# Softplus a step later, expert transfers ahead of C, and B ahead of more front fills in a two-layer scan kernel

**Profiler page.** The page is one execution under the profiler, slowest core; times in us unless marked ns, Lnnn a source line. Parts: engine busy times, 40 slices in busy tenths (PEclk is TensorE's granted clock), DMA queues, the critical chain, the costliest instruction groups (busy, mean ns, idle before and its releaser), DMA issues.

```text
span 2436.0 us, 34256 instructions
## 1 busy us (share of the span) xinstructions
PE 1972.3 (81%) x10936; PEld 1424.6 (58%) x10936; DVE 2062.5 (85%) x1900; ACT 1529.8 (63%) x3026; POOL 1667.3 (68%) x804
## 2 busy tenths in 40 slices
PE   6687888878787888868698897888979879798785
PEld 3355655555564655545465675656766667566564
DVE  3398989989898989989898888888888888888894
ACT  4657574656656564656658576585766857667553
POOL 0457676766757676777867777776777766777764
PEclk8887998889898998889699898997979989799796
DMA  1344443444443443434566666666666666566662
GB/s 43 103 130 129 141 132 131 147 132 139 125 144 122 146 132 127 151 130 139 162 204 203 192 216 186 199 205 195 200 194 207 200 192 201 187 201 203 204 218 94
DMA packets 189113, 396.18 MB, mean 163 GB/s; under 512 B 20800, under 2 KB 105088, under 8 KB 188928
## 3 DMA queue, kind: packets, MB, share of 16 engines
q1 hardware_dynamic: 182880, 384.63, 49.9%
q0 software_dynamic: 4096, 8.40, 1.1%
q10 hardware_dynamic: 1952, 0.87, 0.1%
HBM read 370.36 MB, written 23.46 MB: 162 GB/s over the span
## 4 chain that ended last, share of the span: by engine, by line
PE 34%; issue 24%; DVE 16%; POOL 15%; ACT 7%; DMA 3%; SPq 0%; POOLq 0%; ACTq 0%; DVEq 0%
POOL weighted L942 8%; PE y_ps L894 7%; DVE hs L935 6%; DVE b_ps L927 6%; PE side_ps L494 5%; PE b_ps L876 4%; PE side_ps L391 3%; DMA block_x<-sorted_x 3%; PE side_ps L381 2%; PE side_ps L539 2%; PE side_ps L526 2%; POOL sp_t L980 1%; POOL sorted_x L434 1%; PE side_ps L547 1%; ACT decay L910 1%
## 5 line engine op out<-in xcount | busy, mean ns | idle before, releaser
L942 POOL TENSOR_TENSOR weighted<-hs,c_sb 128x1024 f32<-128x1024 f32 x512 | 1210.6, 2368 | 628.9 <-DVE hs L935 529.9
L935 DVE TENSOR_TENSOR_SCAN hs<-decay,b_ps 128x1024 f32<-128x1024 f32 x512 | 1168.8, 2283 | 22.3
L927 DVE TENSOR_TENSOR b_ps<-u,b_ps 128x1024 f32<-128x1024 f32 x512 | 620.4, 1212 | 154.3 <-PE b_ps L876 146.4
L894 PE MATMUL y_ps<-ident,weighted 128*128 128x128 f32 x4096 | 613.7, 299 | 8.6 <-POOL weighted L942 7.4
L910 ACT ACTIVATE decay<-dt,A 128x1024 f32<-128x1024 f32 x512 | 585.6, 1144 | 39.4 <-DVE hs L935 38.8
L894 PEld LDWEIGHTS y_ps<-ident,weighted 128*128 128x128 f32 x4096 | 546.0, 157 | 103.4 <-issue 36.4
L876 PE MATMUL b_ps<-parts,spread 96*128 96x512 bf16 x1024 | 342.3, 419 | 184.0 <-DVE hs L935 181.5
L876 PEld LDWEIGHTS b_ps<-parts,spread 96*128 96x128 bf16 x1024 | 88.8, 104 | 323.3 <-DVE hs L935 223.0
L494 PE MATMUL side_ps<-xnT,conv_mm 128*128 128x512 f32 x512 | 241.2, 615 | 0.8 <-ACT xl L606 0.8
L606 ACT ACTIVATE xl<-side_ps,conv_b 128x512 f32<-128x512 f32 x64 | 44.0, 688 | 187.0 <-PE side_ps L494 187.0
L494 PEld LDWEIGHTS side_ps<-xnT,conv_mm 128*128 128x128 f32 x512 | 97.4, 198 | 105.2 <-issue 99.6
(11 more groups left out here) (171 smaller groups left out, 2870.9 us busy)
## 6 DMA issues: line engine op xcount, KB each, us to landing
c_sb<-c_rows SPq DMA_DIRECT2D x512, 512.0 KB, 3.8
expert<-in_experts SPq DMA_DIRECT2D x120, 578.0 KB, 4.8
block_x<-sorted_x SPq DMA_DIRECT2D x120, 64.0 KB, 3.5
sorted_y<-block_y SPq DMA_DIRECT2D x120, 64.0 KB, 3.6
x_tok<-in_x SPq DMA_DIRECT2D x8, 512.0 KB, 4.5
x_back<-in_x SPq DMA_DIRECT2D x8, 512.0 KB, 5.9
x<-x_back SPq DMA_DIRECT2D x8, 512.0 KB, 3.3
x_tok<-x SPq DMA_DIRECT2D x8, 512.0 KB, 5.7
```

Source lines behind the costliest of these rows:

```text
L894: mm = pe.matmul(y_ps[:, cols], weighted[third(kr)][:, cols], ident[:, :], is_transpose=True, start=(layer == 1 and n == 0 and j % 4 == 0) ...
L927: dve.tensor_tensor(b_ps[k % 2][:, :], u[:, c, :], b_ps[k % 2][:, :], ALU.mult).then_inc(inject_ready, 1)
L935: dve.tensor_tensor_scan(hs[third(k)][:, :], decay[k % 4][:, :], b_ps[k % 2][:, :], 0.0, ALU.mult, ALU.add)\
L942: pool.tensor_tensor(weighted[third(k)][:, :], hs[third(k)][:, :], c_sb[k % 4][:, :], ALU.mult)\
```

**Timings so far.**

- median of 3 runs: 2434.03 us (2429.28 to 2434.21)
- profiled execution: its time, its span: 2437.77 us, 2436.0 us
- VectorE (DVE) busy: 2062.5 us, 85%
- TensorE (PE) busy: 1972.3 us, 81%
- GpSimd (POOL) busy: 1667.3 us, 68%
- ScalarE (ACT) busy: 1529.8 us, 63%
- scan L935, 512 times: 1168.8 us busy, 2283 ns each
- B times u L927, 512 times: 620.4 us busy, 1212 ns each
- mean granted TensorE clock: 0.875 of full speed

**Reference program.**

```python
def _L0_attn_ref(x):                       # layer 0: selective scan
    xi, gate = split(x @ in_proj_w.T)
    xl = silu(causal_conv(xi, conv_w, 4 taps) + conv_b)
    dt_low, B, C = split(xl @ x_proj_w.T, [64, 80])
    dt = softplus(dt_low @ dt_proj_w.T + dt_proj_b)
    h = h * exp(dt * A) + dt * B * x       # step by step over 1024 positions, 256 channels x 16 states
    y = (h @ C + xl * D) * silu(gate)
    return y @ out_proj_w.T
def _L1_attn_ref(x):                       # layer 1: the same scan, other sides
    left = silu(causal_conv(x @ W_left.T) + conv_b)
    dt = clip(softplus(left @ W_delta.T + b_delta), 1e-4, 10)
    out = scan(left, dt, left @ W_B.T, left @ W_C.T) * silu(x @ W_right.T)
    return layernorm(out, ln_g, ln_b) @ W_out.T
x = hidden_states                          # 8 sequences x 1024 x 128, float32
xn = layernorm(x)
x = x + _L0_attn_ref(xn) * silu(top4_of_16_experts(xn))
xn = layernorm(x)
x = x + _L1_attn_ref(xn) * silu(top1_of_8_experts(xn))   # 128 -> 512 -> 128, each token its own expert
```

**Patch.** The second term of the softplus (VectorE's maximum), GpSimd's addition and the clip come one unit later, with u two units later. The steps of the norm move one unit later, its second half into unit 0 of the next body, and the transposes, x fills, logits, gate, silu and back steps of layer 0 follow by about one unit. In layer 1 the expert block transfers are issued ahead of the C broadcast in each unit, and the first block of the next sequence one unit earlier. GpSimd does the split of B before the softplus step. AFTER_B gains unit 3 in layer 0 and units 0, 1, 4, 6, 9 and 11 in layer 1: in layer 1 units 4, 6, 9 and 11 are those of the four x fills.

```diff
--- before.py
+++ after.py
@@ -220,20 +220,20 @@
 
 
         FRONT = [
-            [(0, "tr0", 0), (0, "tr1", 1), (1, "x00", 0), (2, "x01", 1), (5, "logits", 0), (7, "x10", 0), (9, "x11", 0),
-             (10, "z0", 1), (10, "z1", 0), (11, "z2", 1), (11, "z3", 0), (15, "proj0", 0), (17, "proj1", 0),
+            [(0, "tr0", 0), (1, "tr1", 1), (2, "x00", 0), (3, "x01", 1), (6, "logits", 0), (8, "x10", 0), (10, "x11", 0),
+             (10, "z0", 1), (11, "z1", 0), (11, "z2", 1), (12, "z3", 0), (15, "proj0", 0), (17, "proj1", 0),
              (19, "dt00", 0), (21, "dt01", 0), (23, "dt10", 0), (25, "dt11", 0)],
             [(0, "tr0", 1), (1, "tr1", 1), (2, "logits", 1), (4, "x00", 1), (6, "x01", 1), (7, "ranks", 1), (9, "x10", 1),
              (11, "x11", 1), (12, "z0", 1), (14, "z1", 1), (16, "dt00", 1), (17, "z2", 1), (18, "z3", 1), (19, "dt01", 1),
              (20, "proj0", 1), (22, "proj1", 1), (23, "dt10", 1), (25, "dt11", 1)],
         ]
         BACK = [
-            [(3, "yT0", 0), (3, "yT1", 1), (4, "yT2", 0), (4, "yT3", 1), (6, "out0", 1), (8, "out1", 1)],
+            [(4, "yT0", 0), (4, "yT1", 1), (5, "yT2", 0), (5, "yT3", 1), (7, "out0", 1), (9, "out1", 1)],
             [(3, "yT0", 1), (5, "yT2", 1), (8, "yT1", 1), (10, "yT3", 1), (13, "out0", 1), (15, "out1", 1)],
         ]
         AT = [{n: k for k, n, _ in FRONT[f] + BACK[f]} for f in range(2)]
 
-        AFTER_B = [{0, 1, 2, 13, 15, 17, 19, 21, 23, 25}, {3, 8, 14, 15, 16, 22}]
+        AFTER_B = [{0, 1, 2, 3, 13, 15, 17, 19, 21, 23, 25}, {0, 1, 3, 4, 6, 8, 9, 11, 14, 15, 16, 22}]
         BLOCKS_AFTER_B = {14, 15, 20, 21}
         FIRST_LOGITS, FFN_AT = 11, (12, 2)
 
@@ -441,10 +441,10 @@
 
 
 
-        E_LOAD, E_MEAN, E_RSTD, E_SHIFT, E_NORM = 25, 27, 28, 29, (30, 31)
-        S_GATE, S_SILU_X = (6, 2), (12, 12)
-        S_SILU_Z, S_MUL, S_ADD = (12, 19), 21, (9, 22)
-        S_REST, S_SP, S_U = (19, 23), ((22, 26), (21, 26)), (26, 26)
+        E_LOAD, E_MEAN, E_RSTD, E_SHIFT, E_NORM = 25, 28, 29, 30, (31, UNITS)
+        S_GATE, S_SILU_X = (7, 2), (13, 12)
+        S_SILU_Z, S_MUL, S_ADD = (13, 19), 21, (10, 22)
+        S_REST, S_SP, S_U = (19, 23), ((22, 26), (21, 26)), (28, 28)
         MID, LOW = (0, 2 * NS), (2 * NS, 4 * NS)
 
         def sp_front(sp, B, layer, s, g, q, k):
@@ -452,8 +452,6 @@
                 r = RANK if layer == 0 else 0
                 sp.wait_ge(rows_ready, 2 * g + 2)
                 sp.dma_start(c_dram[q], proj_rows[r + NS:r + 2 * NS, :]).then_inc(c_stored, 16)
-            if layer == 1 and k == UNITS - 1:
-                sp_load_block(sp, B, s, q, 0)
 
         def at(layer, k, names):
 
@@ -583,6 +581,7 @@
                 n = E_NORM.index(k)
                 if n == 0:
                     act.wait_ge(nmr_ready, g + 1)
+                    at_least(act, log_ready, CH * g)
                     if layer == 1:
                         at_least(act, scattered, 16 * TILES * s)
                 for j in range(4 * n, 4 * n + 4):
@@ -815,11 +814,11 @@
                 dve.tensor_scalar(block_expert[q][:, :], expert_f[:, :], float(E1 - 1), None, ALU.min)\
                     .then_inc(experts_ready, 1)
             for c in range(CH):
-                if k == S_SP[layer][c] + 2:
+                if k == S_SP[layer][c] + 3:
                     dve.wait_ge(high_ln, CH * g + c + 1)
                     dve.wait_ge(low_ready, CH * g + c + 1)
                     dve.scalar_tensor_tensor(sp_e[c], sp_e[c], -LN_ERROR, sp_a[c], ALU.add, ALU.max).then_inc(log_ready, 1)
-                if layer == 1 and k == S_SP[layer][c] + 4:
+                if layer == 1 and k == S_SP[layer][c] + 5:
                     dve.wait_ge(dt_ready, CH * g + c + 1)
                     dve.tensor_scalar(dt[q][:, c, :], dt[q][:, c, :], 1e-4, 10.0, ALU.max, ALU.min).then_inc(clipped, 1)
         rest_ready = sem("rest_ready")
@@ -978,7 +977,7 @@
                 if k == S_SP[layer][c] + 1:
                     pool.wait_ge(low_ln, CH * g + c + 1)
                     pool.tensor_tensor(sp_t, sp_t, sp_a[c], ALU.add).then_inc(shifted, 1)
-                if k == S_SP[layer][c] + 3:
+                if k == S_SP[layer][c] + 4:
                     pool.wait_ge(log_ready, CH * g + c + 1)
                     pool.tensor_tensor(dt[q][:, c, :], dt[q][:, c, :], sp_e[c], ALU.add).then_inc(dt_ready, 1)
 
@@ -1122,6 +1121,10 @@
 
             def body(g, like):
                 for k in range(UNITS):
+                    if layer_at(like) == 1:
+                        sp_blocks(sp, (g, like), g - SEQS, like % 2, k)
+                    if layer_at(like + 1) == 1 and k == UNITS - 2:
+                        sp_load_block(sp, (g, like), g + 1 - SEQS, (like + 1) % 2, 0)
                     sp_core(sp, g, k, like % 2, like)
                     if like >= 1:
                         layer, s = local(g - 1, like - 1)
@@ -1134,8 +1137,6 @@
                     if like + 2 < 2 * SEQS and k == E_LOAD:
                         layer, s = local(g + 2, like + 2)
                         sp_load_x(sp, layer, s, g + 2)
-                    if layer_at(like) == 1:
-                        sp_blocks(sp, (g, like), g - SEQS, like % 2, k)
 
             over_bodies(sp, body)
             sp.wait_ge(stored, 16 * (2 * SEQS + 2))
@@ -1248,6 +1249,9 @@
                     if like + 2 < 2 * SEQS:
                         layer, s = local(g + 2, like + 2)
                         act_norm(act, layer, s, g + 2, k)
+                    if like >= 0 and like + 1 < 2 * SEQS and k == 0:
+                        layer, s = local(g + 1, like + 1)
+                        act_norm(act, layer, s, g + 1, UNITS)
                     act_core(act, g, k, like % 2, like)
                     if like + 1 < 2 * SEQS:
                         act_low(act, layer_at(like + 1), g + 1, k)
@@ -1369,8 +1373,8 @@
                         pool_u(pool, g, like % 2, layer_at(like))
                     if like + 1 < 2 * SEQS:
                         layer, s = local(g + 1, like + 1)
+                        pool_split(pool, (g, like), layer, g + 1, (like + 1) % 2, k)
                         pool_front(pool, layer, g + 1, (like + 1) % 2, k)
-                        pool_split(pool, (g, like), layer, g + 1, (like + 1) % 2, k)
                     if like + 2 < 2 * SEQS:
                         pool_norm(pool, g + 2, k)
                     if layer_at(like - 1) is not None:
```

**Effect.** Run time went down by 3.6%.

The changed kernel took 2348.45 us (median of 4 runs, 2342.89 to 2350.43), the kernel before 2434.12 us beside it: 85.7 us less, ratio 0.9644, 95% interval 0.9619 to 0.9670. The forecast was 2384 us with 2345 to 2418, so the result lies 3 us inside the fast end of the range; the saving was 86 us where 50 were forecast.

What follows compares the result with a forecast made beforehand. VectorE was taken to set the pace in the first layer, with TensorE nearly as loaded in the second. The terms summed as 2434 - 37 - 13 - 5 + 5 = 2384 us, with 2345 to 2418 holding it 8 times in 10.

Steps and rivals of the forecast that it cites:

- the half given back: VectorE's softplus wait: part of the 73 us saved returns as waits for B, TensorE being nearly as loaded; half counted, 37 us.
- 73 us of waiting that could go: VectorE at the softplus maximum: 7 x 5.2 + 8 x 4.6 us, nearly all removable by one more unit.
- The later turn: Later norm half and transposes behind B at the turn between sequences: a cost of some 5 us.
- The block transfers: TensorE's block_x waits, 63 us in eight sequences, go by issuing ahead of the C broadcast; VectorE gains a fifth, 13 us.
- B ahead of the x fills: TensorE's order in layer 1: a 3.63 us fill moves behind B, only evening out lumps; about 5 us gained.
- The forecast's way to a slower time: ScalarE at the turn delays decay and side-bank takes over 5 us a sequence, ending near 2450 us; slower by over 0.2%: 0.06.

**Why the direction was right and the size too small.**

**The main cause is the unit given to the softplus: alone it is the largest part, but not all of it is its own.** VectorE, the busiest engine, stood 89.2 us at the softplus maximum (60.2 at the second, 29.0 at the first of each sequence), waiting for ScalarE's low exponential. After the change it stood 10.2 us. With the softplus moved later, its u and the split of B with it, and nothing else of the change, the kernel took 2374.95 us against 2436.96: 62 us of the 86. With the maximum, the addition and the clip put back in the changed kernel, the rest of the change still saved 59 us (2377.54 us): what a part is worth depends on which others are there. The Trainium skill's page "Perfetto Trace Analysis", section "Optimization Strategy", gives the same way of reading: find the gaps on the engine to be sped up, and make what they wait for start sooner or end faster. The trace agrees as to the gap; it was closed in another way, since nothing starts sooner here: VectorE asks later and does its next unit meanwhile.

**The step that missed is the half given back.** The forecast worked out 73 us of waiting that could go, and that was sound: all 73 us went in the fifteen later sequences, and 6 us more in the first. It then struck off half, to 37 us, since TensorE is nearly as loaded and VectorE was expected to stand at B instead. With the softplus alone, waiting at the maximum fell by 72.2 us and 54.6 us did come back, but not at B: 22.9 us at the clip, which now waits for GpSimd's addition (25.5 against 2.6 us), and 31.7 us as longer instructions of VectorE (the last section has the reason for a part of them). VectorE's wait for B did not rise, it fell by 51 us, from 146.4 to 95.4 us, and so the time fell by 62. It also fell in the two other pairs of kernels that differ in the softplus steps alone (93.8 to 83.9 us, and 138.7 to 115.4 us).

Why the wait for B fell is not separated. B has two buffers and waits for the scan before, so while VectorE stands, TensorE's stream soon stands too: TensorE's own wait for a scan ahead of B fell by 24 us (181.5 to 157.2) with the softplus alone. But in one of the other pairs that wait hardly moved (144.0 to 143.2 us). Also, TensorE's same 10936 matmuls took 29.4 us less with the softplus alone (1972.3 to 1942.9 us busy), at a mean granted clock of 0.896 against 0.875. No run held the clock still, so whether the shorter stalls raised it, or it came beside them, stays open.

That the gain is not safe shows in three sequences of layer 0, from scan to scan. The first row is the kernel with only the turn, the places of B, u and the split changed; the second has the softplus steps one unit later besides; the third is the changed kernel, whose layer 0 is the same as that of the second (us of the stretch, then busy us of PE, PEld, DVE, ACT and POOL, the granted clock, the DMA share and GB/s):

```profile
647.93:1057.63 409.70, 333.08 (x1800) 233.06 (x1800) 379.06 (x339) 245.11 (x403) 290.42 (x127) 0.90 0.42 136
```

```profile
631.86:1041.43 409.57, 334.46 (x1800) 235.25 (x1800) 383.84 (x340) 245.45 (x402) 290.54 (x127) 0.89 0.40 136
```

```profile
633.44:1033.12 399.68, 325.97 (x1800) 230.32 (x1800) 382.56 (x339) 245.38 (x402) 290.35 (x127) 0.91 0.42 139
```

From the first to the second, the 9.4 us of waiting at the maximum went and the time stayed: all of it was given back, 4.8 us as busy time of VectorE and the rest as small waits, 1.9 us of them at B. From the second to the third, the same instructions took 9.9 us less, with 8.5 us less busy time of TensorE at a higher granted clock.

**The later turn was given the wrong sign.** It was put down as a cost of some 5 us. With only the turn and the places of B changed (u, the split and the norm's wait for the maximum as in the change), the kernel took 2402.98 us against 2436.22, 33 us less. In the timeline of before, the squares and the reciprocal root of the next norm stood on ScalarE ahead of the low exponential; a unit later they come behind it, and the wait at the second maximum falls from 60.2 to 30.2 us. That is the same wait which the softplus's unit removes, so the two gains overlap: beside the turn, the softplus brings 25 us (2402.98 to 2377.90), not 62. On top of the softplus alone the turn brings nothing that shows (2374.95 to 2377.90). On top of softplus and block transfers it brings some 12 us (2360.57 to 2348.45). No run parts the turn from u and the split of B. Why the turn needs the block transfers for those 12 us is open; the layer times put the gain in layer 1 (1159.3 to 1136.8 us), while the 7 us more in layer 0 (1069.2 to 1076.2) are less than the 8.6 us by which two programs with the same layer 0 differ.

**The block transfers were sized about right for one neighbour and too small for the others.** The forecast was 13 us. On top of the softplus alone they brought 14 us (2374.95 to 2360.57). On top of the turn alone they brought 25 us (2402.98 to 2377.54). Taken out of the changed kernel they cost 29 us, 20 of them in layer 1, the only layer that has blocks; the other 9 are in layer 0, where no block is moved, and are not theirs. The mechanism was as told: TensorE's wait for block_x went from 66.3 to 4.1 us once SyncE issued the load ahead of the C broadcast and its wait for a weighted tile. VectorE felt only a part of it, since most of what TensorE no longer waited for the block it then waited for the scan (157.2 to 202.1 us on top of the softplus alone).

**B ahead of the x fills was right in kind: no gain that can be measured.** Some 5 us were forecast. With B behind the four fills again the kernel took 2349.15 us (2343.59 to 2361.72) against 2348.45. The stall moved from the unit of the fill to the next one (units 6 and 7 together 10.37 us with B behind, 10.55 us with B ahead).

**The forecast's way to a slower time, ScalarE's later fills and norms at the turn holding up the decay,** happened at a small scale: VectorE's wait for the decay rose from 5.3 to 14.5 us. Those 9.2 us are about an eighth of the 79 us that the maximum gave. They belong to the turn: the wait is 11.9 us with the turn and without the softplus steps, and 2.1 us with the softplus alone.

**The errors did not cancel.** The softplus, the turn and the block transfers were all sized too low, and only B ahead of the fills a little too high. The sum came out 36 us too slow, 3 us short of leaving the range.

**What to carry to other kernels.**

When the pacing engine waits for a chain over three engines, move its own step one unit later before anything is made faster; here that took the wait from 89.2 to 17.0 us for 62 us of time. Don't strike off half of such a gain merely because a second engine is nearly as busy: look first whether that engine's waits end on the first one (TensorE's idle time before B was 181.5 us, ended by scans), for then both can fall together. And look where the time can come back: here it did as a wait for the next step of the same chain (22.9 us) and as longer instructions (31.7 us). Before adding up the parts of a change, ask which waits they share: the softplus alone gave 62 us, the turn alone 33 and the block transfers 14 to 29 depending on what stood beside them, and all together gave 86.

**What the runs showed of the hardware that was not expected.**

VectorE's busy time rose by 23 us though it does the same work. The largest part is one group, the second maximum. Before and after (busy, mean ns):

```profile
L821 DVE SCALAR_TENSOR_TENSOR sum_tok<-sum_tok,xn 128x1024 f32<-128x1024 f32 x16 | 24.9, 1558 | 60.2 <-ACT xn L658 60.2
```

```profile
L820 DVE SCALAR_TENSOR_TENSOR sum_tok<-sum_tok,xn 128x1024 f32<-128x1024 f32 x16 | 43.4, 2712 | 8.7 <-ACT xn L657 8.7
```

While VectorE waited for the exponential, GpSimd's product ended (1642.01 us in the timeline of before), and the maximum ran in 1.23 us. Without the wait it meets GpSimd at work: it began 0.96 us into GpSimd's multiply of u, ended 1.1 us after that, and GpSimd's next product, begun 1.12 us before the maximum ended, took 3.35 us where 2.36 is usual. The Trainium skill's page "SBUF — State Buffer", section "SBUF: two separate sides", says that a VectorE operation with two SBUF inputs and a GpSimd operation that reads SBUF exclude each other for the whole instruction. By that rule the maximum, whose two inputs are in SBUF, would wait out GpSimd's multiply and then run about its 1.23 us. The trace agrees, within 0.15 us: from the end of that multiply (1450.12 us) to the end of the maximum (1451.20 us) are 1.08 us.

A copy of eight columns, which has one input only, is held up too. In layer 1 it took 175 ns before, eight times, and 1392 ns on average after: four of the eight still took 170 to 180 ns, the others 1.47 to 3.04 us.

```profile
L765 DVE COPY wanted<-top 128x8 f32<-128x8 f32 x8 | 11.1, 1392 | 0.3
```

```profile
1472.13 0.96 POOL L439 DMA_INDIRECT g_tok<-sorted_y,slot_of  x1 [0.30 <-issue]
...
1472.62 2.90 DVE L765 COPY wanted<-top 128x8 f32<-128x8 f32 x1
...
1473.10 2.37 POOL L941 TENSOR_TENSOR weighted<-hs,c_sb 128x1024 f32<-128x1024 f32 x1
```

The copy ends at 1475.52 us, GpSimd's product at 1475.47, and in the three other cases too it ends 0.04 to 0.05 us after the product. It began 0.48 us before the product, while GpSimd was still at an indirect transfer, so what held it until the product began is not shown. The two groups, 18.5 and 9.7 us, more than account for the 23 us.

Layer 0 gave times that differ by 8.6 us between two programs whose layer 0 is the same, the changed kernel and the one with the block transfers put back. Three of its sequences took 133.1 to 133.4 us at a granted TensorE clock of 0.91 in one and 136.5 us at 0.89 in the other. These are means over stretches at 2.4 GHz and at 1.2 GHz. So a difference of under 10 us in one layer between single profiles of this kernel is not read as an effect of an edit.
